# Gated cross-attention: per-chunk output split, gates, blend and turn, and a last batch normed and stored in two halves

### What does this kernel compute?

```python
def layernorm(x, eps=1e-5):
    return (x - mean(x)) / sqrt(var(x) + eps)

def attend(q_of, k_of, Wq, bq, Wk, bk, Wv, bv):        # single head, width 256
    q, k, v = q_of @ Wq.T + bq, k_of @ Wk.T + bk, k_of @ Wv.T + bv
    return softmax(q @ k.T / sqrt(256)) @ v

c0 = attend(x, ctx, Wq_c, bq_c, Wk_s, bk_s, Wv_s, bv_s)   # direction 0
c1 = attend(ctx, x, Wq_s, bq_s, Wk_c, bk_c, Wv_c, bv_c)   # direction 1
g = sigmoid(concat([c0, c1], -1) @ Wg.T + bg)             # Wg: 256 x 512
x = layernorm(x + g * c0 + (1 - g) * c1)
```

### What does the change do?

Output split (`take_out`): ACT now writes the high part `cTp[0]` from PSUM first, chunk by chunk; DVE computes the low part of each chunk from PSUM with the bias added; only then ACT writes `cT` from the same bank and frees it. Gates: the six matmuls of direction 0 of both chunks come first and wait only for direction 0's low part, then those of direction 1. Blend and turn: both steps of the blend and the transposes go chunk by chunk. The last batch's sum, statistics, power, norm and store run for tiles 0 and 1, then for tiles 2 and 3; the other batches keep one block. The number of matmuls is unchanged.

```diff
@@ -621,10 +621,12 @@
         exped = Signal(kit, "s2_exp")
         scaled = Signal(kit, "s2_scaled", [(k, d, j) for k in range(B) for d in range(2) for j in range(TB)])
         att_out = Signal(kit, "s2_att_out")
-        att_low = Signal(kit, "s2_att_low", [(k, d) for k in range(B) for d in range(2)])
-        mixed = Signal(kit, "s2_mixed", range(B))
+        att_low = Signal(kit, "s2_att_low", [(k, d, c) for k in range(B) for d in range(2) for c in range(DC)])
+        mixed = Signal(kit, "s2_mixed", [(k, c) for k in range(B) for c in range(DC)])
         Q_BANK, K_BANKS, O_BANKS, S_BANKS = 7, (3, 4), (5, 6), (0, 1, 2)
         FIRST_TURN_BEFORE = "V", 1, 0
+        halves = range(0, TB // 2), range(TB // 2, TB)
+        blocks = [(k, TB - 1) for k in range(B - 1)] + [(B - 1, part[-1]) for part in halves]
 
         def s_bank(k, d, j):
             return bank[S_BANKS[((2 * k + d) * TB + j) % 3]]
@@ -716,24 +718,30 @@
                         m.then_inc(bk.full, 1)
 
             def gates(k):
-                PE.wait_ge(att_low.sem, att_low[k, 1])
+                PE.wait_ge(att_low.sem, att_low[k, 0, DC - 1])
                 if k == 0:
                     PE.wait_ge(w_low.sem, w_low["Wg"])
-                for c in range(DC):
-                    bk = bank[K_BANKS[c]]
-                    PE.wait_ge(bk.free, bk.use(("G", k)))
-                    group(bk.ap, [(cut(W["Wg"], slice(None), i, slice(c * P, (c + 1) * P)), cut(cTp, slice(None), i)) for i in range(2 * DC)]).then_inc(bk.full, 1)
+                for d in range(2):
+                    if d:
+                        PE.wait_ge(att_low.sem, att_low[k, 1, DC - 1])
+                    for c in range(DC):
+                        bk = bank[K_BANKS[c]]
+                        if d == 0:
+                            PE.wait_ge(bk.free, bk.use(("G", k)))
+                        m = group(bk.ap, [(cut(W["Wg"], slice(None), i, slice(c * P, (c + 1) * P)), cut(cTp, slice(None), i)) for i in range(DC * d, DC * d + DC)], d == 0, d == 1)
+                        if d:
+                            m.then_inc(bk.full, 1)
 
             def turn_mix(k):
-                PE.wait_ge(mixed.sem, mixed[k])
-                for t in range(TB):
-                    bk = bank[O_BANKS[t // 2]]
-                    if t % 2 == 0:
-                        PE.wait_ge(bk.free, bk.use(("M", k)))
-                    for c in range(DC):
+                for c in range(DC):
+                    PE.wait_ge(mixed.sem, mixed[k, c])
+                    for t in range(TB):
+                        bk = bank[O_BANKS[t // 2]]
+                        if c == 0 and t % 2 == 0:
+                            PE.wait_ge(bk.free, bk.use(("M", k)))
                         m = PE.transpose(bk.ap[:, (t % 2) * D + c * P:(t % 2) * D + (c + 1) * P], mix[:, c, t * P:(t + 1) * P], ident)
-                    if t % 2:
-                        m.then_inc(bk.full, 1)
+                        if c and t % 2:
+                            m.then_inc(bk.full, 1)
 
             for k in range(B + 1):
                 if k < B:
@@ -816,14 +824,15 @@
                     bk = bank[O_BANKS[c]]
                     A.wait_ge(bk.full, bk.full_at["O", k, d])
                     if d == 0 and k and c == 0:
-                        A.wait_ge(mixed.sem, mixed[k - 1])
                         gbk = bank[K_BANKS[1]]
                         A.wait_ge(gbk.full, gbk.full_at["G", k - 1])
+                    A.activation(cTp[0][:, DC * d + c, :], bk.ap, ACT.Identity, bias=bias0[:, 3 * d + 2, c:c + 1], scale=1.0).then_inc(att_out.sem, att_out.inc((k, d, c)))
+                if d == 0 and k:
+                    A.wait_ge(mixed.sem, mixed[k - 1, DC - 1])
+                for c in range(DC):
+                    bk = bank[O_BANKS[c]]
+                    A.wait_ge(att_low.sem, att_low[k, d, c])
                     A.activation(cT[:, DC * d + c, :], bk.ap, ACT.Identity, bias=bias0[:, 3 * d + 2, c:c + 1], scale=1.0).then_inc(bk.free, 1)
-                for c in range(DC):
-                    bk = bank[O_BANKS[c]]
-                    A.wait_ge(bk.free, bk.free_at["O", k, d])
-                    A.activation(cTp[0][:, DC * d + c, :], cT[:, DC * d + c, :], ACT.Copy).then_inc(att_out.sem, att_out.inc((k, d, c)))
 
             def gates(k):
                 for c in range(DC):
@@ -902,13 +911,17 @@
                 V.tensor_tensor(PT[z][1], bk.ap, plain(PT[z][0]), ALU.subtract).then_inc(bk.free, 1)
 
             def take_out(k, d):
-                V.wait_ge(att_out.sem, att_out[k, d, DC - 1])
-                V.tensor_tensor(cTp[1][:, DC * d:DC * d + DC, :], cT[:, DC * d:DC * d + DC, :], plain(cTp[0][:, DC * d:DC * d + DC, :]), ALU.subtract).then_inc(att_low.sem, att_low.inc((k, d)))
+                for c in range(DC):
+                    bk, i = bank[O_BANKS[c]], DC * d + c
+                    V.wait_ge(att_out.sem, att_out[k, d, c])
+                    V.scalar_tensor_tensor(cTp[1][:, i, :], bk.ap, bias0[:, 3 * d + 2, c:c + 1], plain(cTp[0][:, i, :]), ALU.add, ALU.subtract).then_inc(att_low.sem, att_low.inc((k, d, c)))
 
             def difference(k):
                 if k:
                     obk = bank[O_BANKS[1]]
                     V.wait_ge(obk.full, obk.full_at["M", k - 1])
+                for c in range(DC):
+                    V.wait_ge(bank[O_BANKS[c]].free, bank[O_BANKS[c]].free_at["O", k, 1])
                 V.tensor_tensor(mix, cT[:, 0:DC, :], cT[:, DC:2 * DC, :], ALU.subtract).then_inc(own.sem, own.inc(("difference", k)))
 
             def blend(k):
@@ -917,13 +930,12 @@
                     V.wait_ge(bk.free, bk.free_at["G", k])
                     if c == 0:
                         V.wait_ge(own.sem, own["difference", k])
-                    m = V.scalar_tensor_tensor(mix[:, c, :], gate[:, c, :], 1.0, mix[:, c, :], ALU.add, ALU.mult)
-                m.then_inc(own.sem, own.inc(("twice", k)))
-                V.wait_ge(own.sem, own["twice", k])
-                V.scalar_tensor_tensor(mix, mix, 0.5, cT[:, DC:2 * DC, :], ALU.mult, ALU.add).then_inc(mixed.sem, mixed.inc(k))
-
-            def add_turned(k):
-                for t in range(TB):
+                    V.scalar_tensor_tensor(mix[:, c, :], gate[:, c, :], 1.0, mix[:, c, :], ALU.add, ALU.mult).then_inc(own.sem, own.inc(("twice", k, c)))
+                    V.wait_ge(own.sem, own["twice", k, c])
+                    V.scalar_tensor_tensor(mix[:, c, :], mix[:, c, :], 0.5, cT[:, DC + c, :], ALU.mult, ALU.add).then_inc(mixed.sem, mixed.inc((k, c)))
+
+            def add_turned(k, tiles=range(TB)):
+                for t in tiles:
                     bk = bank[O_BANKS[t // 2]]
                     if t % 2 == 0:
                         V.wait_ge(bk.full, bk.full_at["M", k])
@@ -931,22 +943,24 @@
                     if t % 2:
                         m.then_inc(bk.free, 1)
 
-            def average(k):
-                for t in range(TB):
+            def average(k, tiles=range(TB)):
+                last = tiles[-1]
+                for t in tiles:
                     if t % 2 == 0:
                         V.wait_ge(bank[O_BANKS[t // 2]].free, bank[O_BANKS[t // 2]].free_at["M", k])
                     m = V.bn_stats(stats[:, t, :], summed[:, t, :])
-                m.then_inc(own.sem, own.inc(("s2 stats", k)))
-                V.wait_ge(own.sem, own["s2 stats", k])
-                for t in range(TB):
+                m.then_inc(own.sem, own.inc(("s2 stats", k, last)))
+                V.wait_ge(own.sem, own["s2 stats", k, last])
+                for t in tiles:
                     m = V.bn_aggr(mv[:, t, :], stats[:, t, :])
-                m.then_inc(averaged.sem, averaged.inc(("s2", k)))
-
-            def normed(k):
-                V.wait_ge(rooted.sem, rooted["s2", k])
-                for t in range(TB):
+                m.then_inc(averaged.sem, averaged.inc(("s2", k, last)))
+
+            def normed(k, tiles=range(TB)):
+                last = tiles[-1]
+                V.wait_ge(rooted.sem, rooted["s2", k, last])
+                for t in tiles:
                     m = V.tensor_scalar(X[:, k * TB + t, :], summed[:, t, :], mv[:, t, 0:1], rstd[:, t:t + 1], ALU.subtract, ALU.mult)
-                m.then_inc(own.sem, own.inc(("s2 normed", k)))
+                m.then_inc(own.sem, own.inc(("s2 normed", k, last)))
 
             for k in range(B + 1):
                 if k < B:
@@ -981,7 +995,7 @@
                 if k < B:
                     find_peak(k, 1, 0)
                     find_peak(k, 1, 1)
-                if k:
+                if 0 < k < B:
                     add_turned(k - 1)
                 if k < B:
                     take_turned(k, 0, 0)
@@ -996,25 +1010,32 @@
                     take_turned(k, 0, 2)
                     take_turned(k, 0, 3)
                     over_sum(k, 1, 3)
-                if k:
+                if 0 < k < B:
                     average(k - 1)
                 if k < B:
```

(71 more changed lines are left out.)

### Where does the old version spend its time?

One profiled execution on the slowest core, in us unless ns is written; L12 is line 12 of the kernel. 1 busy time (PEld: TensorE's weight loads), 2 busy tenths in 40 slices (PEclk: granted clock), 3 DMA queues, 4 the chain that ended last, 5 costly groups with the idle time before them and its releaser, 6 DMA issues.

```text
span 1901.7 us, 23713 instructions
## 1 busy us (share of the span) xinstructions
PE 1651.6 (87%) x7455; PEld 1210.4 (64%) x7455; DVE 1165.3 (61%) x2243; ACT 1010.6 (53%) x1942; POOL 983.1 (52%) x832
## 2 busy tenths in 40 slices
PE   5999985999963999999997999999999999589882
PEld 2677773878852667666665666667767666466651
DVE  5766664666647686978856665675576574642223
ACT  2254443554521577766774776676676675232222
POOL 3100002243325476767882775685585585178885
PEclk9999996999996799999998999999999999689996
DMA  6000004344336323232112111121121021268777
GB/s 221 1 12 21 14 23 152 107 119 132 80 75 168 82 45 101 45 100 45 23 39 78 35 38 27 37 60 26 34 63 27 26 57 29 68 146 187 186 174 177
DMA packets 98225, 146.42 MB, mean 77 GB/s; under 512 B 22871, under 2 KB 63516, under 8 KB 95270
## 3 DMA queue, kind: packets, MB, share of 16 engines
q1 hardware_dynamic: 69472, 106.75, 19.5%
q0 software_dynamic: 18432, 26.36, 7.7%
q10 hardware_dynamic: 10198, 11.80, 2.1%
HBM read 102.09 MB, written 36.41 MB: 73 GB/s over the span
## 4 chain that ended last, share of the span: by engine, by line
PE 35%; POOL 12%; issue 7%; DVE 7%; ACT 5%; DMA 4%; ACTq 0%; SPq 0%; DVEq 0%; POOLq 0%
PE bank L2159 7%; POOL acc_scratch L2978 5%; POOL STp_lo L1913 3%; PE bank L2214 3%; POOL rows L2962 3%; PE bank L2244 3%; PE bank L2258 2%; PE bank L2260 2%; PE bank L2245 2%; PE bank L2259 2%; PE bank L2232 2%; PE bank L1586 2%; PE bank L1523 2%; PE bank L1597 2%; ACT ST_use L2332 2%
## 5 line engine op out<-in xcount | busy, mean ns | idle before, releaser
L2519 POOL TENSOR_TENSOR STp_lo_use<-ST_use,STp_hi_use 128x512 fp32r<-128x512 f32 x256 | 338.0, 1330 | 185.6 <-ACT ST_use L2332 184.7
L1913 POOL TENSOR_TENSOR STp_lo<-ST,STp_hi 128x512 fp32r<-128x512 f32 x192 | 245.1, 1294 | 112.5 <-ACT ST L1671 111.7
L2410 DVE TENSOR_REDUCE nmax_use<-bank 128x1 f32<-128x512 f32 x256 | 173.1, 679 | 99.0 <-PE bank L2232 96.4
L2328 ACT ACTIVATE STp_hi_use<-bank 128x512 fp32r<-128x512 f32 x256 | 153.1, 598 | 148.3 <-PE bank L2260 146.0
L1797 DVE TENSOR_REDUCE nmax<-bank 128x1 f32<-128x512 f32 x256 | 171.5, 684 | 72.3 <-PE bank L1586 71.8
L1586 PE MATMUL bank<-rows_k,rows_q 65*128 65x512 f32 x256 | 132.3, 523 | 39.2 <-DVE nmax L1797 21.7
L1668 ACT ACTIVATE STp_hi<-bank 128x512 fp32r<-128x512 f32 x192 | 116.8, 609 | 77.4 <-PE bank L1597 77.0
L2332 ACT ACTIVATE ST_use<-bank 128x512 f32<-128x512 f32 x256 | 152.5, 596 | 2.4 <-POOL STp_lo_use L2519 2.4
L1671 ACT ACTIVATE ST<-bank 128x512 f32<-128x512 f32 x192 | 118.0, 615 | 0.0
L2978 POOL DMA_INDIRECT acc_scratch<-res,sidx_all x64 | 102.1, 1595 | 24.3 <-issue 18.9
L2244 PE MATMUL bank<-qs,ks 128*128 128x512 f32 x256 | 104.0, 406 | 9.0 <-ACT ST_use L2332 4.7
(11 more groups left out here) (463 smaller groups left out, 4639.0 us busy)
## 6 DMA issues: line engine op xcount, KB each, us to landing
stage<-in_W SPq DMA_DIRECT2D x16, 1024.0 KB, 4.8
Wgu<-in_Wgu SPq DMA_DIRECT2D x32, 384.0 KB, 3.3
rows_q<-hop_scratch SPq DMA_DIRECT2D x32, 256.0 KB, 4.2
ks<-ks SPq DMA_DIRECT2D x64, 128.0 KB, 2.2
rinv<-rinv_scratch SPq DMA_DIRECT2D x64, 128.0 KB, 3.0
rows_k<-hop_scratch SPq DMA_DIRECT2D x24, 256.0 KB, 5.5
hop_scratch<-qkp_hi SPq DMA_DIRECT2D x20, 256.0 KB
X<-acc_scratch SPq DMA_DIRECT2D x8, 512.0 KB, 5.8
```

What stands on the lines that cost most here:

```text
L1913: G.tensor_tensor(parts_of(u)[1], ST[u % TB], plain(parts_of(u)[0]), ALU.subtract).then_inc(low.sem, low.inc(u))
L2328: A.activation(STp[u % NHI][0], bk.ap, ACT.Exp)
L2410: V.tensor_reduce(nmax[:, (h % 2) * TB + j:(h % 2) * TB + j + 1], bk.ap, AX.X, ALU.max, negate=True).then_inc(bk.free, 1)
L2519: G.tensor_tensor(STp[u % NHI][1], ST[u % NFULL], plain(STp[u % NHI][0]), ALU.subtract).then_inc(low["pool"].sem, low["pool"].inc(u))
```

### What were the times without the change?

| what | value |
|---|---|
| time, median of 3 | 1902.87 us (1900.31 to 1905.67) |
| time of the profiled execution | 1903.06 us, span 1901.7 us |
| mean granted TensorE clock | 0.942 of full |
| PE busy / DVE / ACT / POOL, whole span | 87% / 61% / 53% / 52% |
| gated stage | about 130 to 311 us of the span |
| last batch: last weighing matmul ends | 289.50 us |
| last batch: tanh of a chunk, ACT | 0.69 us |
| last batch: first blend step of a chunk / second step of both chunks, DVE | 0.69 / 1.22 us |
| last batch: output copy with bias, ACT, 2 chunks / high part, ACT, 2 chunks / low part, DVE, both | 1.38 / 1.14 / 1.23 us |
| last batch: sum x4 / statistics x4 / aggregate x4 / norm x4, DVE | 1.61 / 1.40 / 0.38 / 1.38 us |
| last batch: power -0.5 of 128x4, POOL | 1.04 us |

### What did the forecast say?

TensorE was taken to bound the batch loop (busy 52.37 of 55 us), with the gain in the last batch: 4.8 + 0.6 + 0.5 + 0.7 = 6.6 us, plus 0.5 us of loop, 7.1 us. Forecast 1895.8 us, range 1890.0 to 1899.5.

### Did it help?

The kernel needs nearly the same time, 0.49% less.

The changed kernel takes 1892.86 us (median of 6 executions, 1888.27 to 1895.32) against 1901.95 us for the kernel before (1895.48 to 1906.11): 9.1 us less, ratio 0.9951 with a 95% interval of 0.9929 to 0.9974.

The account below looks back on a forecast made before the run.

Parts of the forecast that it names:

- The loop: Loop over the batches: added VectorE work against next scores' maxima starting earlier; 0 to 1 us gained, 0.5 us in the sum.
- the gates no longer wait for the output split: Last batch: direction 0's twelve matmuls directly follow the weighing, hiding the split at full clock; gates end 4.8 us earlier.
- Blend and transposes by chunks: Last batch, behind the gates: 0.6 us off the last blend step and 0.5 us from sums starting earlier.
- blending by chunks: Last batch, behind the gates: takes 0.6 us off the last blend step.
- turning by chunks: Last batch: sums start after two transposes instead of four, 0.5 us less.
- Halves for the last batch: Last batch: first power and part of the store overlap VectorE's second half, last norm halved; 0.7 us less.
- The step that failed: After the last rows' store (310.01 before, 303.4 forecast): barrier, gather (313.91) and the mixture stage move with it.
- The way to a slower kernel: Output splits: ScalarE's waits hold output banks; about 2 us reaching TensorE in each of seven loses 14 us: 1910 us; slower 0.03.

### Why was the prediction right, and where its terms were off?

The forecast was 7.1 us less; 9.1 us less was measured (ratio 0.9951, 0.9929 to 0.9974). The traces of the two kernels put 8.6 us on the change: 7.27 us from the end of the last batch's weighing to the next stage's first gather (24.41 to 17.14 us), and 3 x 0.45 us in the loop over the batches. The loop is read from its pitch, the time from one batch's output split to the next batch's, which went from 53.97 to 53.52 us. The executions of one kernel lie up to 16 us apart, so every part below is judged by one trace of each kernel and not by total times.

**Main cause: in the last batch the gates no longer wait for the output split (forecast 4.8 us; measured 4.79 us).** Before, TensorE waited 3.07 us for direction 1's low part, and then ran the first seven steps of its 24 gates matmuls at 0.45 us instead of 0.235 us, as its clock had fallen from 2.4 to 1.2 GHz (granted 0.50 from 292.5 to 295.8 us). In the changed kernel the first gates matmul starts 0.24 us behind the start of the last weighing matmul, all 24 run at full clock, and the gates end 5.59 us behind the end of the weighing instead of 10.38 us. Two parts of the change work on this same wait, and each alone brings most of the gain. In the kernel before, with the gates' order alone 6.15 us were measured, with the new output split alone 7.42 us; with the order undone in the changed kernel 7.41 us, with the split undone 6.13 us. Alone they save 4.23 and 2.96 us, together 4.79 us and not 7.19 us. The second effect, the clock, needs only one of them: behind the wait of 1.56 us that the split alone leaves, the matmuls still went on at 0.39 us each at 2.4 GHz, whereas behind 3.07 us, in the one trace that has this wait, they did not. The Trainium skill (TensorE: Matmul & The Clock Gate, section "Part 1: The HAM clock gate") tells of a gate that halves the array's clock by how busy TensorE has lately been, on a period not tied to the kernel's start; these traces agree, with 1.2 GHz behind the 3.07 us and not behind the two waits of 1.56 us, and, for the free period, with the drain below, where the same wait was followed by a fall in some traces and not in others.

**Blend and transposes by chunks (forecast 1.1 us; measured 1.2 us in the tail, of which 0.74 us at equal clock, and with a cost in the loop that was missed).** From the end of the gates to the first sum it is 2.71 us instead of 3.92 us. Of the 1.21 us, 0.47 us belong to the clock. In the kernel before, TensorE's clock had come back to 2.4 GHz in the gates and fell a second time behind the wait of 2.76 us for the blend, so that its eight transposes took 1.97 us. With the old blend and turn and no such fall 1.09 us and, to the first sum, 3.45 us were measured. Of four traces with this wait two show the fall, one of them behind gates that ran at full clock throughout, and none of the four with the shorter waits of the chunks (0.7 to 1.8 us) does; whether the chunks prevent it is not shown. So the size came out right in part by luck: at equal clock blending by chunks brought 0.53 us (0.6 forecast) and turning by chunks 0.21 us (0.5 forecast). What the forecast did not see is the loop: there the transposes by chunks let only two of eight run ahead of a wait for the second output bank, against four by tiles, and the wait grew from 0.98 to 1.20 us. With blend and turn put back as before, the pitch of a batch was 53.29 us instead of 53.52 us, so three batches pay 0.7 us, and the part nets about 0.5 us, or nothing where the clock is equal.

**Halves for the last batch (forecast 0.7 us up to the store; measured 0.69 us, of which 0.50 us are the halves, and 0.58 us behind it that was not in the sum).** From first sum to last store of rows it is 5.52 us instead of 6.21 us, and from that store to the gather 3.32 us instead of 3.90 us. With one block put back in the changed kernel it was 6.02 and 3.90 us; the other 0.19 us up to the store come from the clock too, as the four sums beside the slow transposes took 1.61 us and otherwise 1.41 us. The step that failed was to move barrier and gather along with the store unchanged: the gather waits for the landing, and the last store now carries 256 KB, with 2.3 us to land (median of the two) in place of 3.0 us for 512 KB. The Trainium skill (DMA: Bandwidth & Descriptors, section "Anatomy of one DMA — SWDGE (gpsimd) path") splits a transfer issued by GpSimd into a fixed part of about 2.0 us and one that grows with the bytes. For these stores, issued by SyncE, the trace agrees in kind: half the bytes saved 0.7 of 3.0 us, not half.

**The loop (forecast 0 to 1 us, 0.5 us in the sum; measured 1.35 us): the mis-sized term.** Its mechanism was named rightly. ScalarE writes the high part first, so VectorE is free for the next scores' first maximum sooner, and the exponential starts 2.80 us behind the split's start instead of 4.31 us. TensorE had waited 0.4 us per batch for it, in three batches; these waits are gone. The kernel before, then the kernel before with the new split alone:

```profile
190.41 0.69 ACT L807 ACTIVATE prob<-bank,nmax 128x512 f32<-128x512 f32 x1 [1.89 <-DVE nmax L890]
191.24 0.50 PE L644 MATMUL bank<-K_hi,Q_hi 128*128 128x512 f32 x1 [0.41 <-ACT prob L807]
191.58 0.39 PE L644 MATMUL bank<-K_lo,Q_hi 128*128 128x512 f32 x1
...
189.98 0.69 ACT L807 ACTIVATE prob<-bank,nmax 128x512 f32<-128x512 f32 x1
191.75 0.39 PE L644 MATMUL bank<-K_hi,Q_hi 128*128 128x512 f32 x1
191.98 0.39 PE L644 MATMUL bank<-K_lo,Q_hi 128*128 128x512 f32 x1
```

Such a wait costs more than its length. Without it a matmul starts 0.16 us ahead of the end of the one before, which is lost here, and the next one follows after 0.34 us instead of 0.23 us. Together with the 0.41 us of waiting these make up the 0.66 us, within rounding; within a batch the two traces part here and nowhere else. The split is worth 0.65 us per batch (54.17 us with the split put back, 53.31 us in the kernel before with the split alone, against 53.97 us), and the transposes' 0.2 us come off. The order of the gates does nothing here (54.01 us with it alone in the kernel before).

**The way to a slower kernel, that ScalarE's new waits for VectorE hold the output banks and stop TensorE, did not come about.** In the changed kernel TensorE's waits show none for it. ScalarE's own idle time in front of its later copy was 0.19 us in three of the eight splits and nothing in the others:

```profile
172.22 1.32 ACT L835 ACTIVATE cT<-bank,bias 128x512 f32<-128x512 f32 x2 [0.19 <-DVE cTp_lo L917]
...
188.62 1.37 ACT L835 ACTIVATE cT<-bank,bias 128x512 f32<-128x512 f32 x2
```

**What stays open.** In the two profiled executions the drain of the last batch, between its two output splits, also took 1.76 us less (12.24 to 10.48 us). 0.18 us of this is a shorter wait for the turned probabilities (2.80 to 2.62 us). Nearly all the rest is the clock: before, it fell behind that wait (granted 0.94 from 260 to 289 us), and in the changed kernel it did not (1.00). This can't be put on the change, and it is not in the 8.6 us. (With it the two traces part by 10.4 us from the first output split to the gather; as the changed kernel's first split came 1.4 us later, the gather came 9.0 us earlier.) Of the eight kernels traced, all three with the old split show the fall (drain 12.2 to 13.5 us), but so do two of the five with the new one (11.8 and 11.9 us), behind the same wait of 2.62 us, and three don't (10.5 us). Whether 0.2 us less wait makes the fall rarer would need many more traces. Nor can total times settle single parts: behind the gather the eight traces took between 1579.8 and 1587.8 us for the same work, a spread of 8.0 us, nearly the whole gain.

### What carries over to other kernels?

Gains that remove the same wait do not add up: value each alone and both together before summing. Where a pipeline drains, start the half of the work whose inputs are ready and let it cover the preparation of the rest; a wait there costs its own length and, where TensorE's clock falls behind it, slow matmuls as well (3.07 us and seven steps of 0.215 us more, 1.5 us, here). A rearrangement made for the drain also runs in the loop, where finer pieces can put work behind a wait that coarser ones had put before it: here turning by chunks costs each batch of the loop 0.2 us, and keeping it to the last batch (not tried) is the next thing to test.

### What did the runs show of the hardware?

- A wait of TensorE of about 2.6 to 2.8 us at the same place in the program was followed by a fall to 1.2 GHz in five of eight traces; none followed the two waits of 1.56 us, and one followed the only wait of 3.07 us. Behind the wait of 2.76 us ahead of the turn the clock fell in two of four traces.
- The fall also stretches what is short: the eight transposes of the turn took 1.97 us at 1.2 GHz and 1.09 us at 2.4 GHz, behind the same wait of 2.76 us.
- TensorE's matmul of 512 columns behind a wait of 0.41 us cost 0.25 us on top of the wait, for overlap with its neighbours that was lost.
- GpSimd's power of 128x2 took 0.71 and 0.73 us, that of 128x4 1.04 us: halving the elements took off a third.
